# Raw transposed keys by a converting DMA in place of normalised keys transposed on TensorE, in a causal attention block with a gated low-rank FFN

**Profiler page.** The page is one execution under the profiler, slowest core; times in us unless marked ns, Lnnn a source line. Parts: engine busy times, 40 slices in busy tenths (PEclk is TensorE's granted clock), DMA queues, the critical chain, the costliest instruction groups (busy, mean ns, idle before and its releaser), DMA issues.

```text
span 1738.5 us, 39703 instructions; the slowest of 8 cores (1721.6 to 1738.5 us)
## 1 busy us (share of the span) xinstructions
PE 1549.5 (89%) x13316; PEld 1234.4 (71%) x13316; DVE 786.4 (45%) x1627; ACT 724.4 (42%) x1654; POOL 125.7 (7%) x226
## 2 busy tenths in 40 slices
PE   4765669789989999999999999999999999999984
PEld 1454547667768787778787878887788788788862
DVE  1544635553735454453536353536352534443433
ACT  2446474433434444353343443443344333343322
POOL 3111111000000000000010100010000000000000
PEclk8987889899999999999999999999999999999987
DMA  7464565744646368492683782793684277357510
GB/s 213 159 213 139 182 193 176 213 146 134 209 156 219 135 214 256 150 281 84 225 265 136 236 274 96 227 299 126 229 276 177 100 257 257 109 202 255 195 49 25
DMA packets 71778, 325.31 MB, mean 187 GB/s; under 512 B 9135, under 2 KB 9263, under 8 KB 49056
## 3 DMA queue, kind: packets, MB, share of 16 engines
q1 hardware_dynamic: 39168, 209.73, 35.7%
q0 software_dynamic: 32416, 113.03, 20.9%
HBM read 262.78 MB, written 58.20 MB: 185 GB/s over the span
## 4 chain that ended last, share of the span: by engine, by line
PE 72%; DVE 9%; DMA 6%; ACT 5%; issue 4%; DVEq 3%; ACTq 1%; POOL 0%; SPq 0%; POOLq 0%
PE psO L1320 22%; PE psS L1297 21%; PE psE L1464 6%; PE psE L1347 6%; PE psE L1404 6%; PE psE L1273 4%; DMA s_xs<-xkv 2%; DVE s_rinv L1034 2%; DMA s_xs<-wqt 1%; DVE s_tmp L1046 1%; PE psE L1246 1%; DMA vscr<-s_xk 1%; DVE s_xh L1054 1%; DVEq L1017 1%; PE psE L1475 1%
## 5 line engine op out<-in xcount | busy, mean ns | idle before, releaser
L1320 PE MATMUL psO<-s_ptb,s_vtile 128*128 128x256 bf16 (+1 forms) x4352 | 559.2, 272 | 29.2 <-DVE s_ptb L1007 19.0
L1297 PE MATMUL psS<-s_qp,s_ktile 128*128 128x256 bf16 (+1 forms) x4352 | 554.1, 272 | 34.6 <-ACT s_ptb L774 19.2
L1297 PEld LDWEIGHTS psS<-s_qp,s_ktile 128*128 128x128 bf16 x4352 | 413.3, 99 | 114.5 <-issue 41.2
L1320 PEld LDWEIGHTS psO<-s_ptb,s_vtile 128*128 128x128 bf16 x4352 | 419.8, 99 | 83.4 <-issue 33.0
L774 ACT ACTIVATE s_ptb<-psS,s_cst 128x256 bf16<-128x256 f32 (+1 forms) x544 | 253.4, 468 | 344.4 <-PE psS L1297 321.5
L1027 DVE TENSOR_TENSOR s_acc<-s_acc,s_ptb 128x256 f32<-128x256 f32 (+1 forms) x528 | 220.3, 417 | 302.0 <-ACT s_ptb L774 256.2
L1464 PE MATMUL psE<-s_bw,s_xnT 128*128 128x512 bf16 x488 | 118.5, 387 | 1.6 <-ACT s_xnT L855 1.6
L1071 DVE SCALAR_TENSOR_TENSOR s_av<-psE,s_sc_a,s_cbc 128x512 f32<-128x512 f32 x60 | 45.1, 751 | 161.9 <-PE psE L1404 161.5
L1404 PE MATMUL psE<-s_wfc,s_hT 128*128 128x512 bf16 x480 | 113.4, 379 | 2.1 <-DVE s_cbc L959 2.1
L1347 PE MATMUL psE<-s_yb,s_wv 128*128 128x256 bf16 x960 | 114.6, 273 | 0.0
L1347 PEld LDWEIGHTS psE<-s_yb,s_wv 128*128 128x128 bf16 x960 | 93.8, 98 | 10.8
(11 more groups left out here) (183 smaller groups left out, 1295.2 us busy)
## 6 DMA issues: line engine op xcount, KB each, us to landing
s_ktile<-kscr SPq DMA_DIRECT2D x84, 1024.0 KB, 6.8
s_vtile<-vscr SPq DMA_DIRECT2D x84, 1024.0 KB, 9.9
s_xs<-xkv POOLq DMA_DIRECT2D x64, 512.0 KB, 6.5
s_xb<-xq POOLq DMA_DIRECT2D x32, 512.0 KB, 7.5
out<-s_xb POOLq DMA_DIRECT2D x32, 512.0 KB, 3.9
vscr<-s_xk SPq DMA_DIRECT2D x48, 256.0 KB, 7.8
kscr<-s_ks SPq DMA_DIRECT2D x48, 256.0 KB, 6.7
yscr<-s_xh POOLq DMA_DIRECT2D x15, 512.0 KB, 3.3
```

The lines of the kernel that those rows point to most:

```text
L1297: mm = e.matmul(out=bank_of(b)[:, lo:256], lhsT=ktile[:, ko:ko + 128], rhs=qp[:, qo + lo:qo + GQ], start=c == 0, stop=c == NCH - 1)
L1320: mm = e.matmul(out=psO[:, c * GQ + lo:(c + 1) * GQ], lhsT=vtile[:, vo:vo + 128], rhs=pt_ap(m, lo), start=ms == 0 and c % 2 == 0, stop=las ...
```

**Old kernel.**

| | before |
|---|---|
| times of the kernel, two runs | 1742.32 and 1955.38 us (median 1848.85) |
| the profiled execution, its own time | 1740.11 us |
| its span, slowest core (core 0); all cores | 1738.5 us; 1721.6 to 1738.5 |
| TensorE (PE) busy; weight loads (PEld) | 1549.5 us (89%); 1234.4 us (71%) |
| VectorE (DVE) busy | 786.4 us (45%) |
| ScalarE (ACT) busy | 724.4 us (42%) |
| GpSimd (POOL) busy | 125.7 us (7%) |
| DMA traffic | 325.31 MB, mean 187 GB/s |
| share of 16 DMA engines: hardware_dynamic queue; software_dynamic queue | 35.7%; 20.9% |
| chain that ended last, by engine | PE 72%, DVE 9%, DMA 6%, ACT 5%, issue 4% |

**Reference program.**

```python
u = _layernorm(x)                                  # per row, eps 1e-5
q, k, v = u @ Wq, u @ Wk, u @ Wv                   # all 1024 x 1024
scores = where(causal, q @ k.T / 32, -inf)
h = _layer_norm(softmax(scores) @ v + v, gamma, beta)
x = x + _layernorm(h @ Wfc + bfc)
z = _layernorm(x)
logits = z @ router_W.T + router_b                 # 6 experts, the best 2 weighted
x = x + _layernorm(z @ base_W.T + base_b           # 1024 x 1024
                   + (z @ shared_A.T) @ shared_B.T # rank 16
                   + sum_e w_e * (z @ A_e.T) @ B_e.T)   # rank 16 each
```

**Modification.** Keys are no longer normalised and transposed on the core. The host hands over a second copy of the tokens, transposed (`xkt`, float32); a converting DMA on GpSimd's queue brings it as bf16 into the key slots (blocks 0 to 3) or into `kscr` (blocks 4 to 15). The mean is taken out through the rows of Wk, which are centred when they are loaded, and 1/sigma of a key becomes the scale of the exponential (keys lie on partitions there). The stage `pt`, with its transposes and copies, is gone; `pa`, `pr`, `pb` stay, for the values. The query rows need both mean and 1/sigma along the free axis: these factors go through a small tensor in DRAM (`rscr`) and come back broadcast to all partitions (`rl`, into `tmp`), and GpSimd multiplies and subtracts (`xq`). Wq comes by converting DMA straight into `bw`, its first half of columns first. Early loads of Wk, x and the later weights are issued by SyncE's queue into 5 buffers (`xs` and the two `xb`), later ones by GpSimd's into 3.

```diff
-        for lag, st in ((3, "pt"), (2, "pb"), (1, "pr"), (0, "pa")):
+        for lag, st in ((2, "pb"), (1, "pr"), (0, "pa")):
...
     if g == 0:
-        return sb(1)
+        return [[("kd", 0, 2)]] + xe(other(1), own(2))
...
     if g + 2 < NG:
-        return sb(g + 2)
+        return [[("kc", 0, g + 2)]] + xe(own(g + 2), other(g + 2))
...
-    for c in range(2 * NCH):
-        out.append(("pc", 0, c))
+    for e in x_entries(own(0)):
+        out.extend(e)
+    out.append(("rl", 0, 0))
+    for c in range(NCH):
+        out.append(("pc", "wk", c))
+    out += [("xq", 0, 0), ("xq", 0, 1)]
     out.append(("A0", 0, 0))
...
-            if g and n == len(steps) // 2:
-                if g + 1 < NG:
-                    out.append(("xh", g + 1, 0))
+            if g and g + 1 < NG and n == 0:
+                out.append(("rl", g + 1, 0))
+            for u in range(2):
+                if g + 1 < NG and n == (u + 1) * len(steps) // 3:
+                    out.append(("xq", g + 1, u))
...
 # sync
+                for n in range(XSE):
+                    load(e, n)
...
+                        if ms % 4 == 2:
+                            o = (sbk % 2) * 4
+                            e.wait_ge(rq_rdy, 2 * (sbk + 1))
+                                e.dma_start(
+                                    out=rscr[sbk].rearrange("k p -> p k"),
+                                    in_=rq[:, o:o + 4]).then_inc(
+                                        rs_out[sbk % 2], 16)
+                    elif stage == "rl":
+                        e.wait_ge(rs_out[g % 2], 16 * (g // 2 + 1))
+                        if g:
+                            e.wait_ge(xq_rdy, 2 * g)
+                        if g >= 2:
+                            e.wait_ge(y_done, 4 * (g - 1))
+                        e.dma_start(
+                            out=tmp[:],
+                            in_=rscr[g:g + 1].rearrange(
+                                "a k p -> a (k p)").broadcast_to(
+                                    [128, 512])).then_inc(rb_in, 16)
...
 # gpsimd
+                def xq_load(g, u):
+                    e.dma_start(
+                        out=xq_ap(g, u),
+                        in_=dr["xkt"][g][:, 2 * u * D:(2 * u + 1) * D],
+                    ).then_inc(xq_in[xq_buf(g, u)], 16)
+                def k_direct(s):
+                    e.dma_start(
+                        out=ktile[:, s * NCH * KT:(s + 1) * NCH * KT],
+                        in_=dr["xkt"][s]).then_inc(kd_in[s], 16)
+                for c in range(NCH):
+                    e.dma_start(out=bw[:, c * D:c * D + 512],
+                                in_=dr["wqt"][c][:, 0:512]).then_inc(
+                                    wq_in[c], 16)
+                    if c < 2:
+                        xq_load(0, c)
...
+                    if stage == "kd":
+                        k_direct(ms)
+                    elif stage == "kc":
+                        e.dma_start(out=kscr[ms],
+                                    in_=dr["xkt"][ms]).then_inc(
+                                        kc_done[ms], 16)
+                    elif stage == "xq":
...
+                        e.wait_ge(rb_in, 16 * (g + 1))
+                        x3 = xq_ap(g, u).rearrange("p (c q) -> p c q", c=NCH)
...
+                        e.tensor_mul(out=x3, in0=x3,
+                                     in1=row(u)).then_inc(xqm_rdy, 1)
+                        e.wait_ge(xqm_rdy, n + 1)
+                        e.tensor_sub(
+                            out=xh[:, o:o + D].rearrange(
+                                "p (c q) -> p c q", c=NCH),
+                            in0=x3, in1=row(2 + u)).then_inc(xq_rdy, 1)
...
 # scalar
-                    elif stage == "pt":
...
-                        e.activation(out=dst,
-                                     in_=bank.bitcast(BF16),
-                                     func=AF.Copy).then_inc(free[b], 1)
...
                         e.activation(out=pt_ap(m, lo),
                                      in_=bank_of(b)[:, lo:256],
-                                     func=AF.Exp, scale=SCALE,
+                                     func=AF.Exp, scale=rk[:, kt:kt + 1],
                                      bias=cst[:, 1:2]).then_inc(free[b], 1)
...
 # vector: even rows of Wk (ScalarE takes the odd ones)
-                            e.tensor_copy(out=wfc[:, c * D:(c + 1) * D],
-                                          in_=xs_ap(ms)).then_inc(
-                                              xs_free[ms % XS], 1)
+                        e.bn_stats(out=st_n[:, 0:6], in_=x[:, 0:512])
+                        e.bn_stats(out=st_n[:, 6:12], in_=x[:, 512:1024])
+                        e.bn_aggr(out=st_n[:, 12:14], in_=st_n[:, 0:12])
+                        e.tensor_scalar(
+                            out=wfc[:, ms * D:(ms + 1) * D], in0=x,
+                            scalar1=st_n[:, 12:13], scalar2=None,
+                            op0=ALU.subtract).then_inc(xs_free[SLOT[n]], 1)
...
 # stage fin
-                        e.wait_ge(xh_in[g % YR], 16 * (g // YR + 1))
+                        e.wait_ge(xq_rdy, 2 * min(g + 2, NG))
...
 # tensor
-                    elif stage == "pt":
...
-                        for c in range(NCH):
-                            mm = e.transpose(
...
                         if nth == 1:
-                            e.wait_ge(ks_rdy, 4 * slot + ms % 4 + 1)
+                            e.wait_ge(kd_in[slot], 16)
```

More of the change, by code:

```diff
@@ L28 @@
 XS = 3
+XSE = 5
 XB = 2
@@ L34 @@
 NH = 113
[L38 to L49, removed]
+SRCS = {"wk": "wkt", "wv": "wv", "wf": "wfc", "bw": "basewt", "x": "xkv"}
 EPI = [[], ["h0"], ["h1"], ["h2"], ["h3"], ["ss"], ["a0"], ["a1"], ["v0"], [],
@@ L79, in x_entries @@
     out = []
-    for k in range(n + 3):
+    for k in range(n + 2):
         e = []
-        for lag, st in ((3, "pt"), (2, "pb"), (1, "pr"), (0, "pa")):
+        for lag, st in ((2, "pb"), (1, "pr"), (0, "pa")):
             if 0 <= k - lag < n:
@@ L94, in w_entries, with own, other @@
         if k >= 1:
-            e.append(("wd", 0, items[k - 1]))
+            e.append(("wd",) + items[k - 1])
         if k < n:
-            e.append(("ws", 0, items[k]))
+            e.append(("ws",) + items[k])
         out.append(e)
     return out
+def own(s):
+    return [4 * s, 4 * s + 2]
+def other(s):
+    return [4 * s + 1, 4 * s + 3]
 def prep_of(g):
-    nth = lambda k: [NTH[k, c] for c in range(NCH)]
-    sb = lambda *k: x_entries([4 * i + j for i in k for j in range(4)])
+    nth = lambda k: [(k, c) for c in range(NCH)]
+    xe = lambda *t: x_entries(sum(t, []))
     if g == 0:
-        return sb(1)
+        return [[("kd", 0, 2)]] + xe(other(1), own(2))
     if g == 1:
-        return sb(2) + w_entries(nth("wv"))
+        return [[("kd", 0, 3)]] + xe(other(2), own(3)) + w_entries(nth("wv"))
     if g == 2:
-        return sb(3) + w_entries(nth("wf"))
+        return ([[("kc", 0, 4)]] + xe(other(3), own(4))
+                + w_entries(nth("wf")))
     if g == 3:
-        return sb(4) + w_entries(nth("bw") + [NTH["lb", 0]])
+        return ([[("kc", 0, 5)]] + xe(other(4), own(5))
+                + w_entries(nth("bw") + [("lb", 0)]))
     if g == 4:
-        return sb(5, 6)
+        return [[("kc", 0, 6)]] + xe(other(5), own(6), other(6))
     if g + 2 < NG:
-        return sb(g + 2)
+        return [[("kc", 0, g + 2)]] + xe(own(g + 2), other(g + 2))
     return []
@@ L122, in schedule @@
     out = []
-    for c in range(2 * NCH):
-        out.append(("pc", 0, c))
+    for e in x_entries(own(0)):
[4 more added lines that the diff above has]
+    out += [("xq", 0, 0), ("xq", 0, 1)]
     out.append(("A0", 0, 0))
-    xe = x_entries(list(range(4)))
     for k in range(8):
         out.append(("A1", 0, k))
-        if k < len(xe):
-            out.extend(xe[k])
-    out.append(("xh", 0, 0))
+    for e in x_entries(other(0) + own(1)):
+        out.extend(e)
+    out.append(("rl", 1, 0))
     for j in range(4):
@@ L217, with item_of, stage_slots @@
 ORDER = schedule()
+XSEQ = [t for st, _, t in ORDER if st == "pa"]
+XPOS = {t: n for n, t in enumerate(XSEQ)}
+def item_of(tag):
+    if tag[0] in ("pa", "pb"):
+        return ("x", tag[2])
+    return (tag[1], tag[2])
+ITEMS = [item_of(tag) for tag in ORDER if tag[0] in ("pa", "pc", "ws")]
+NTH = {it: n for n, it in enumerate(ITEMS)}
+NEARLY = NTH["lb", 0] + 1
+def stage_slots():
+    slots, nth, after_, seen = [], [], {}, {}
+    for n in range(len(ITEMS)):
+        s = n % XSE if n < NEARLY else (n - NEARLY) % XS
+        if s in seen:
+            after_.setdefault(seen[s][-1], []).append(n)
+        nth.append(len(seen.setdefault(s, [])))
+        seen[s].append(n)
+        slots.append(s)
+    return slots, nth, after_, {s: len(v) for s, v in seen.items()}
+SLOT, SLOT_NTH, LOADS_AFTER, SLOT_USES = stage_slots()
 MBASE = [sum(4 * (k + 1) for k in range(g)) for g in range(NG)]
@@ L314, in kv_places @@
```

(179 more changed lines are left out.)

190 lines of the change are left out of this document (95 added, 95 removed).

**Estimate beforehand.** Loads and the preparation of tiles and weights were to set the pace in the first 500 us, TensorE's matmuls from 500 to 1700 us. Sum: 1740 - 17 - 8 - 15 = 1700 us, range 1660 to 1745 us.

**Outcome.** Change in run time: +10.3%.

The kernel became slower by a tenth: the ratio to the kernel before is 1.103 (95% interval 1.099 to 1.107), with medians of 1923.96 us (12 runs) and 1746.66 us (10 runs). The profiled execution took 1922.19 us, with a span of 1920.7 us on core 6; the forecast was 1700 us.

A forecast was written before the change was run, and what follows sets the result against it.

The forecast's parts named there:

- The new work: GpSimd's multiplies, factors through DRAM and converting loads: ahead of their use, costing only in groups 0 to 3, no separate term.
- Slower if the first groups stand behind GpSimd's queue: First 500 us: raw-key loads ahead of query rows double the idle 130 us, some 1790 us; slower by over 2%: 0.11.
- 17 us for the transposes behind 500 us: Behind 500 us: removed transposes cost TensorE 17.29 us, nearly all on the path, so 17 us come off.
- 8 us for the start: Start of the kernel: earlier loads and a first product on half of Wq were to save 8 us.
- 15 us for the rest of the first 500 us: Early groups up to 500 us: shorter waits and a few transposes gone were to save 15 us.
- The DMA engines take the extra key reads behind 500 us: Behind 500 us: DMA engines, at a share of 0.58, were to take the extra key reads.

**Why the prediction was wrong.**

The forecast was a gain of 40 us, to 1700 us; the kernel lost about 180 us.

**The main cause is the store of the row factors: 16 times 2 KB, each written to DRAM as 512 packets of 4 bytes.** Without it the changed kernel takes 1764 us instead of 1924, and the same store put into the old kernel, where nothing waits for it, takes that from 1743 to 1842 us. For much of the time that it is in flight the DMA traffic nearly stops: in the same 16 us of the old kernel the rate falls from 262 to 20 GB/s, and a load that another queue issued takes 20.48 us to land, where the median was 6.5 us. Why such packets do this is not shown, nor whether it takes the stores of all eight cores at once. It costs 9.0 points (hundredths of the old time) of the 10.3 that were lost. Of these, 6.0 are this hold-up (about 104 us) and 3.0 are the wait for its landing (about 53 us), 41.69 us for the first one, with SyncE's later loads standing behind it. The rest of the distance is the remaining route: the broadcast, GpSimd's arithmetic, and query rows loaded later and in float32, 1.7 points together (about 29 us). With the whole route away, the kernel is at 0.996 of the old time, so even then the gain is 7 us and not 40.

Point by point:

- *"The new work ... stands a third to two thirds of a group ahead of its use, and costs something only in groups 0 to 3; it is within these sums."* This is the step that failed. It gave the factors' way through DRAM no term of its own, and took it for a matter of latency: it asked when the result is needed, and not what the transfer does to the others. In its place the runs showed 157 us for the store (104 us of hold-up, 53 us of wait) and 29 us for the rest of the route. The diff holds the warning: the destination is written transposed, so neighbouring numbers of a partition lie 512 bytes apart in DRAM, and each is a packet. The Trainium skill, in "DMA: Bandwidth & Descriptors", section "Rules for kernel authors", says that a non-contiguous last dimension is lowered to one descriptor per element; the packet count agrees (16 stores of 512 numbers are 8192, and with the store added the old kernel has 8448 more packets under 512 bytes). The same page of the Trainium skill, section "Specifications", puts the smallest transfer for full rate at 512 bytes, with a read-modify-write below. With 16-byte packets, 128 a store, the kernel came to 1789.54 us, so 7.6 of the store's 9.0 points go with the form of its packets; whether their number or their size matters more was not tried, and no run here shows a read-modify-write as such.
- *Slower if the first groups stand behind GpSimd's queue and its 2 MB loads of raw keys, some 1790 us; slower by over 2% at a chance of 0.11.* Right in the place (the first 500 us) and in that query rows come late, wrong in the cause: with all loads of raw keys in place and the store gone, the loss was some 22 us. The sum was off too: 130 us more of idle time, less gains of 40 us, make 1830 us from 1740, and not 1790.
- *17 us for the transposes behind 500 us.* The mechanism was right, the size somewhat large. In the changed kernel with no route of factors the time behind 500 us is 9 us shorter on the slowest core (1229.5 us against 1238.5), and 14 us shorter on the mean of the cores. TensorE is busy for 29.8 us less in all, where the transposes had been 43.0 us, as its other matmuls took 13 us more.
- *8 us for the start and 15 us for the rest of the first 500 us.* Nothing of it came, even without the factors. At 500 us that run had done 2671 matmuls against 2684 of the old kernel without its transposes, and its first query product began 6.5 us later. The five buffers and the second queue issue more at once, but the loads then take longer: in the first 50 us the share of the DMA engines was 0.99 instead of 0.75, at nearly the same rate (216 against 206 GB/s). A converting load of Wq stood in the chain for 42.89 us, and a load of Wv for 26.09 us, where the old kernel's median was 4.5 us.
- *The DMA engines take the extra key reads behind 500 us.* Right: with the store gone TensorE is busy for 1162.81 us of the 1200 us behind 500 us, against 1164.16 us in the old kernel, of which 17.29 us were transposes.

**What to carry to other kernels.**

Price a small transfer by its packets, not by its bytes: look at the innermost run on the DRAM side, and if it is a single number, change the layout (each partition's numbers together, the reader striding instead), or keep the values on the chip. In the profile, look for stretches in which GB/s falls far while loads are under way, whatever the DMA share says, and for loads whose time to landing grows though their size did not. Compare the work that two kernels have done by the count of matmuls, since busy time can grow without more work (here 351.30 us for 2671 matmuls against 344.7 us for 2684). Before taking a side path as hidden because its result is needed late, ask what it shares with everything else, and which in-order queue waits for it.

**What the runs showed of the hardware.**

- Packets of 4 bytes written to DRAM hold up transfers of other queues too. With 16 such stores added to the old kernel, GpSimd's loads of token tiles landed in 9.7 us (median) instead of 6.5 us; in the changed kernel they took 12.7 us with the stores and 7.4 us without. The DMA share does not tell it: it was 0.76 at 31 GB/s in one stretch, 0.37 at 20 GB/s in another.
- The exponential became slower on ScalarE once its scale was a value per partition instead of a constant: 563 ns against 474 ns for 128 x 256, and 567 ns in the run with no route of factors. ScalarE was busy for 36% of the span; what this cost was not measured, and no run changed it alone.
- VectorE's additions of 128 x 256 float32 took 478 ns on the mean in the changed kernel instead of 425 ns, 476 ns in the run without the store, and 425 ns again in the run where GpSimd did no arithmetic, which also had no broadcast:

```profile
L1180 DVE TENSOR_TENSOR s_acc<-s_acc,s_ptb 128x256 f32<-128x256 f32 x496 | 237.3, 478 | 336.5 <-ACT s_ptb L905 292.5 <-issue 10.7
```

```profile
L1138 DVE TENSOR_TENSOR s_acc<-s_acc,s_ptb 128x256 f32<-128x256 f32 x496 | 211.0, 425 | 295.6 <-ACT s_ptb L863 251.2 <-issue 11.1
```

The first line is of the changed kernel, the second of the run without the route of factors.
